# The last turn of a kernel-attention layer turned on TensorE, work moved across the meeting of two stages and inside their turns

### Which function is being tuned?

```python
def gnn0(x, wq, wk, wm, bm):          # wm = adj
    q = einsum('c,bcn->bn', wq, x); k = einsum('c,bcn->bn', wk, x)
    scores = leaky(q[:, None, :] + k[:, :, None], 0.01)
    agg = einsum('bcn,bmn->bcm', x, softmax(scores))
    return relu(einsum('oc,bcm->bom', wm, agg) + bm[None, :, None])

def gnn1(x, support, kernel, bias):   # support = kernel = adj
    return einsum('bnf,nm->bmf', x, support * kernel) + bias

def gnn23(h, mask, W_lang, W_grav, W_V, W_O, gate, log_sigma):   # mask = adj
    z_l = h @ W_lang.T; z_g = h @ W_grav.T; v = h @ W_V.T
    zn = z_l / norm(z_l)
    A_l = relu(zn @ zn^T) * not_eye
    d2 = max(sq + sq^T - 2 z_g @ z_g^T, 0)
    A_g = exp(-d2 / (2 exp(log_sigma)^2)) * not_eye
    K = w * row_normalise(A_l * mask) + (1 - w) * row_normalise(A_g * mask)
    return (K @ v) @ W_O.T

x = layernorm(x + gnn0(x)); x = layernorm(x + gnn1(x))
x = layernorm(x + gnn23(x, layer 2)); x = layernorm(x + gnn23(x, layer 3))
```

### Which lines change?

- First stage: the transpose of `qtop` leaves the middle of the attention, the one of `kexp` goes behind those of `oT`, so that all 13 transposes of a turn stand in one run between the two halves of the hop; `oT` is waited for chunk by chunk. ScalarE makes `oT` ahead of the exponentials, VectorE makes `qmax` later and the first residual ahead of the first `e_max`.
- Where the stages meet: the wait for the first stage's last stores leaves the end of that stage and stands at the head of the second stage's queues of SP, POOL, ACT and DVE, not of PE. The scalars of the layer, the removal of the diagonal from `adj_off` and the split of the first `wvo` move from ahead of the opening's products into them.
- Second stage, each turn: the residuals of the pair before move ahead on DVE (two of them ahead of `half_transposed(1)`, the third ahead of `whole_gram(0)`).
- Last turn (`FINAL`): the Gram matrices are completed by accumulating PE transposes into PSUM, the column norms are spread by PE transposes, the kernel matrix is transposed on PE, and the pair's own attention (`y`) is made in the same turn. Its residual rows are loaded into `x_tr`. No transpose of that turn goes through DRAM.

```diff
+        self.rows_stored = ctx.enter_context(nc.semaphore("l_rows_stored"))
 
...
+        y_stored = coming.rows_stored
...
-            sp.wait_ge(y_stored, 16 * BATCH)
 
...
         @block.gpsimd
         def _(pool):
...
                     hop_high(n - 1)
+                outputs(n)
                 if coming:
                     exponentials(n + 1)
-                outputs(n)
-                if coming:
...
@@ -606,18 +605,18 @@
                 if earlier:
                     hop_row_stats(n - 2, par, 0)
                     hop_row_stats(n - 2, par, 1)
-                if coming:
-                    shifts(n + 1)
                 if before:
                     hop_low(n - 1)
                 denominators(n)
                 if earlier:
                     second_moments(n - 2)
+                if coming:
+                    shifts(n + 1)
                 if before:
                     hop_out(n - 1, 1 - par, 0, earliest)
+                first_residual(n, 0)
                 if coming:
                     e_max(n + 1, 0)
-                first_residual(n, 0)
                 first_residual(n, 1)
                 if coming:
                     e_max(n + 1, 1)
@@ -696,7 +695,6 @@
 
             def attention_out(m, c, coming):
                 if c == 0:
-                    pe.wait_ge(oT_ready, NN * m + NN)
                     if coming:
 
                         pe.wait_ge(y_lo, NN * (m + 1) + NN)
@@ -704,6 +702,7 @@
 
                         pe.wait_ge(s0_ready, NC * m)
                 for i in range(NN):
+                    pe.wait_ge(oT_ready, NN * m + i + 1)
                     ins = nc.tensor.transpose(ring[:, OUT_BANK[c], i * P:(i + 1) * P], oT[:, i, c * P:(c + 1) * P],
                                               ident[:])
                 ins.then_inc(o_full, 1)
@@ -735,15 +734,15 @@
                 attention(n, par, 0)
                 attention(n, par, 1)
                 attention(n, par, 2)
-                if coming:
-                    spread_q(n + 1)
                 attention(n, par, 3)
                 if before:
                     hop(n - 1, 1 - par, 0, coming)
                 if coming:
-                    spread_k(n + 1)
+                    spread_q(n + 1)
                 attention_out(n, 0, coming)
                 attention_out(n, 1, coming)
+                if coming:
+                    spread_k(n + 1)
                 if before:
                     hop(n - 1, 1 - par, 1, coming)
...
-SHORT = BETWEEN
+
+FINAL = ("r0", "k0", "k1", "r1", "v0", "v1", "k2", "k3", "v2", "v3", "h0", "h1", "y0", "y1", "y2", "y3")
...
+    return sum({"k": 0, "c": 0, "d": 0, "r": 0, "y": 0, "a": 3, "b": 3}.get(n[0], 1) for n in names)
...
                 return v2[:, HI, i], v2[:, LO, i]
+            if name[0] == "h":
+                return (kT2[:, h, i].rearrange("p m f -> p (m f)") for h in (HI, LO))
...
         def _(sp):
+            sp.wait_ge(operands.rows_stored, 16 * BATCH)
...
-                step(layer * PAIRS + LAST, LAST - 1, LAST, 1 if more else None, TURNOVER if more else SHORT, layer)
+                if more:
+                    step(layer * PAIRS + LAST, LAST - 1, LAST, 1, TURNOVER, layer)
+            sp.wait_ge(xT_ready, ND * LAYERS * PAIRS)
+            sp.dma_start(x_tr[:], pair_rows(LAST)).then_inc(last_rows, 16)
             for b in range(B):
-                store(LAYERS * PAIRS - 1, LAST, b)
+                store(LAYERS * PAIRS - 2, LAST - 1, b)
+            for b in range(B):
+                store(LAYERS * PAIRS - 1, LAST, b, x_tr)
...
         def _(pool):
+            pool.wait_ge(operands.rows_stored, 16 * BATCH)
...
+                if names is FINAL:
+                    norms(u, 0)
+                    norms(u, 1)
+                    kernel_low(u - 1, 1)
+                    for b in range(B):
+                        row_scales(u - 1, b)
+                    for b in range(B):
+                        pool.wait_ge(y_ready, BC * (u - 1) + NC * (b + 1))
+                        row_scales(u, b)
+                    return
...
-            kernel_low(LAYERS * PAIRS - 1, 1)
-            for b in range(B):
-                row_scales(LAYERS * PAIRS - 1, b)
...
-            layer_scalars(0)
+            act.wait_ge(operands.rows_stored, 16 * BATCH)
             for t in range(ND):
                 x_high(0, 0, t)
-            act.wait_ge(wvo_full, 1)
...
+                if name == "b1":
+                    act.wait_ge(wvo_full, 1)
+                    nc.scalar.activation(wvo2[:, HI], operands.wide[:], ACT.Copy).then_inc(wvo_hi, 1)
+                elif name == "l0":
+                    layer_scalars(0)
...
+                def exps_of_banks(b):
+
+                    act.wait_ge(gram_summed, b + 1)
+                    act.wait_ge(gbias_ready, b + 1)
+                    for i in range(NC * b, NC * (b + 1)):
+                        nc.scalar.activation(t_g[:, i], gram[:, i, 1], ACT.Exp, bias=gbias[:, i:i + 1],
+                                             scale=inv_s2[:]).then_inc(eg_ready, 1)
+
...
+                if names is FINAL:
+                    halves_out(0, 0)
+                    halves_out(0, 1)
+                    halves_out(1, 0)
+                    exps_of_banks(0)
+                    halves_out(1, 1)
+                    kernel_high(u - 1, 1)
+                    exps_of_banks(1)
+                    highs("v0", "v1")
+                    normalise(u - 1, 0)
+                    highs("v2", "v3", "h0", "h1")
+                    normalise(u - 1, 1)
+                    for b in range(B):
+                        normalise(u, b, x_tr)
+                    return
...
-            dve.wait_ge(consts_loaded, 48)
-            layer_scalars(0)
-            for t in range(ND):
-                x_transposed(0, t)
-
-            for c in range(NC):
+            def without_diagonal(c):
                 block_ = adj_off[:, c, c * P:(c + 1) * P]
                 step(nc.vector.tensor_tensor(t_g[:, c, 0:P], block_, ident[:], ALU.mult))
                 step(nc.vector.tensor_tensor(block_, block_, t_g[:, c, 0:P], ALU.subtract))
-            dve.wait_ge(wvo_hi, 1)
-            nc.vector.tensor_tensor(wvo2[:, LO], operands.wide[:], wvo2[:, HI].bitcast(F32),
-                                    ALU.subtract).then_inc(first_vo, 1)
+
+            dve.wait_ge(operands.rows_stored, 16 * BATCH)
+            for t in range(ND):
+                x_transposed(0, t)
+            dve.wait_ge(consts_loaded, 48)
             for name in OPENING:
                 if name[0] in "ab":
                     half_product_low(FIRST, name)
@@ -1303,6 +1340,14 @@
                     mirrored(FIRST, name)
                 else:
                     low(FIRST, name, 1)
+                if name in ("c1", "b1"):
+                    without_diagonal(("c1", "b1").index(name))
+                elif name == "b2":
+                    dve.wait_ge(wvo_hi, 1)
+                    nc.vector.tensor_tensor(wvo2[:, LO], operands.wide[:], wvo2[:, HI].bitcast(F32),
+                                            ALU.subtract).then_inc(first_vo, 1)
+                elif name == "l0":
+                    layer_scalars(0)
...
+                def exp_shifts(b):
+                    of = slice(NC * b, NC * (b + 1))
+                    dve.wait_ge(nsq_ready, BC * u + NC * (b + 1))
+                    nc.vector.tensor_scalar(gbias[:, of], nsq[:, of], inv_s2[:], None, ALU.mult).then_inc(gbias_ready, 1)
+
+                def adjacency_of_bank(b):
+
+                    dve.wait_ge(ring_full, order.filled(f"r{b}"))
+                    bank = order.bank(f"r{b}")
+                    for c in range(NC):
+                        nc.vector.tensor_tensor(t_l[:, NC * b + c], ring[:, bank, 0:C], adj_off[:, c],
+                                                ALU.mult).then_inc(ring_free if c == NC - 1 else last_adjr, 1)
+
+                def cosines_of_banks(b):
+
+                    dve.wait_ge(gram_summed, b + 1)
+                    dve.wait_ge(last_adjr, b + 1)
+                    dve.wait_ge(ring_free, order.filled(f"r{b}"))
+                    for i in range(NC * b, NC * (b + 1)):
+                        dve.wait_ge(eg_ready, BC * u + i + 1)
+                        nc.vector.scalar_tensor_tensor(
+                            out=t_l[:, i], in0=gram[:, i, 0], scalar=0.0, in1=t_l[:, i],
+                            op0=ALU.max, op1=ALU.mult, accum_out=deg[:, b, 0, i - NC * b:i - NC * b + 1]).then_inc(tl_ready, 1)
+
+                def own_residual(i):
+                    name = f"y{i}"
+                    dve.wait_ge(ring_full, order.filled(name))
+                    if i == 0:
+                        dve.wait_ge(last_rows, 16)
+                    nc.vector.tensor_tensor(x_tr[:, i], ring[:, order.bank(name)], x_tr[:, i],
+                                            ALU.add).then_inc(ring_free, 1)
+                    dve.wait_ge(ring_free, order.filled(name))
```

(137 more changed lines are left out.)

### Where does the old version spend its time?

One profiled execution on the slowest core, in us unless ns is written; L12 is line 12 of the kernel. 1 busy time (PEld: TensorE's weight loads), 2 busy tenths in 40 slices (PEclk: granted clock), 3 DMA queues, 4 the chain that ended last, 5 costly groups with the idle time before them and its releaser, 6 DMA issues.

```text
span 1830.5 us, 32309 instructions
## 1 busy us (share of the span) xinstructions
PE 1780.4 (97%) x8984; PEld 1498.1 (82%) x8984; DVE 1493.7 (82%) x4338; ACT 935.4 (51%) x2075; POOL 731.2 (40%) x815
## 2 busy tenths in 40 slices
PE   6999999999999999999999999999999999999994
PEld 6999999997678888888888877678888888888873
DVE  4888888887488888888888876588888888888875
ACT  5787888885344444444444444344444444444432
POOL 5889899896132222233222222222223322222321
PEclk8999999999999999999999999999999999999997
DMA  2333333345366667666666765266766666676644
GB/s 87 116 115 125 115 115 122 109 146 179 82 133 169 167 161 169 170 151 161 168 166 162 168 179 152 75 173 155 165 162 175 156 167 167 162 164 174 156 133 132
DMA packets 440865, 270.21 MB, mean 148 GB/s; under 512 B 288368, under 2 KB 362864, under 8 KB 440816
## 3 DMA queue, kind: packets, MB, share of 16 engines
q1 hardware_dynamic: 440816, 269.63, 56.0%
HBM read 168.83 MB, written 100.73 MB: 147 GB/s over the span
## 4 chain that ended last, share of the span: by engine, by line
PE 60%; DVE 6%; issue 5%; DMA 2%; POOL 1%; ACT 1%; SPq 0%; ACTq 0%; POOLq 0%; DVEq 0%
PE l_ring L1520 23%; PE l_ring L1562 14%; PE wide L1599 12%; PE l_ring L1566 11%; DMA half_blocks<-l_turned 1%; DVE l_turned L1373 1%; PE l_ring L1545 0%; DVE l_v L1239 0%; DVE l_stats L1314 0%; DVE l_uT L1239 0%; SPq L989 0%; DVE l_s L1312 0%; DVE l_turned L1383 0%; DVE l_t_l L1447 0%; DVE l_half L1393 0%
## 5 line engine op out<-in xcount | busy, mean ns | idle before, releaser
L1083 POOL TENSOR_TENSOR l_kT<-l_kT 128x512 fp32r<-128x512 f32 x64 | 82.8, 1294 | 703.1 <-ACT l_kT L1156 703.1
L1520 PE MATMUL l_ring<-l_wvo,l_xT 128*128 128x512 f32 x1536 | 358.5, 389 | 0.0
L1520 PEld LDWEIGHTS l_ring<-l_wvo,l_xT 128*128 128x128 f32 x1536 | 288.2, 188 | 60.0 <-DVE l_v L1239 0.2
L1120 ACT ACTIVATE l_uT<-l_ring 128x512 fp32r<-128x512 f32 x256 | 151.4, 596 | 271.6 <-PE l_ring L1566 271.4
L1599 PE MATMUL wide<-l_uT,l_xT 128*128 128x512 f32 x1024 | 237.4, 389 | 0.0
L1599 PEld LDWEIGHTS wide<-l_uT,l_xT 128*128 128x128 f32 x1024 | 192.1, 188 | 40.1 <-DVE l_uT L1239 0.2
L1239 DVE TENSOR_TENSOR l_uT<-l_ring,l_uT 128x512 fp32r<-128x512 f32 x256 | 168.2, 677 | 66.7 <-ACT l_uT L1120 63.3
L1520 PE MATMUL l_ring<-l_v,l_kT 128*128 128x512 f32 x768 | 187.9, 394 | 17.0 <-issue 11.8
L691 PE MATMUL wide<-a_y,a_e 128*128 128x258 f32 x1536 | 194.0, 285 | 1.9 <-POOL a_e L329 1.9
L691 PEld LDWEIGHTS wide<-a_y,a_e 128*128 128x128 f32 x1536 | 189.3, 191 | 2.5 <-POOL a_e L329 2.5
L1520 PEld LDWEIGHTS l_ring<-l_v,l_kT 128*128 128x128 f32 x768 | 146.3, 191 | 48.5 <-issue 12.2
(11 more groups left out here) (144 smaller groups left out, 3271.5 us busy)
## 6 DMA issues: line engine op xcount, KB each, us to landing
l_x_tr<-out_x SPq DMA_DIRECT2D x128, 256.0 KB, 4.7
half_blocks<-l_turned SPq DMA_DIRECT2D x256, 128.0 KB, 3.2
l_halfT<-half_blocks SPq DMA_DIRECT2D x64, 512.0 KB, 4.6
l_s<-out_x SPq DMA_DIRECT2D x32, 1024.0 KB, 6.5
out_x<-l_s SPq DMA_DIRECT2D x64, 512.0 KB, 4.9
a_x_in<-in_x SPq DMA_DIRECT2D x32, 512.0 KB, 3.2
a_x_res<-in_x SPq DMA_DIRECT2D x32, 512.0 KB, 4.1
out_x<-a_yout SPq DMA_DIRECT2D x32, 512.0 KB, 2.8
```

The lines of the kernel that those rows point to most:

```text
L1083: nc.gpsimd.tensor_tensor(lo, kT[:, b].rearrange("p q x t -> p x q t"), hi.bitcast(F32), ALU.subtract).then_inc(kT_ready, 1)
L1120: nc.scalar.activation(target(name, par)[HI], ring[:, order.bank(name)], ACT.Copy).then_inc(hi_ready, 1)
L1520: ins = nc.tensor.matmul(ring[:, bank], lhs(l, k), rhs(r, k), start=(n == 0), stop=(n == 3 * len(ks) - 1))
```

### How fast was the old version?

| | value |
|---|---|
| time, median of 3 runs | 1830.46 us (1828.04 to 1831.96) |
| the profiled execution | 1832.27 us; span 1830.5 us |
| PE busy | 1780.4 us (97%) |
| DVE / ACT / POOL busy | 1493.7 (82%) / 935.4 (51%) / 731.2 us (40%) |
| PE busy in 430 to 470 us (the stages meet) | 35.94 of 40 us |
| PE busy in 490 to 1770 us | 1276.84 of 1280 us |
| PE busy in 1795 to 1830.5 us | 10.63 of 35.5 us, granted clock 0.68 |

### What was predicted before the run?

Up to the last turn the kernel was taken as bound by TensorE, so only its waits or its own work count. 1830.5 - 15 - 3 - 1 = 1811.5, say 1812 us, between 1804 and 1821.

### Did it help?

Change in run time: +0.36%.

The changed kernel took 1836.15 us (median of 8 runs, 1833.72 to 1839.72) against 1829.86 us for the kernel before (8 runs, 1826.04 to 1833.82): ratio 1.0036, 95% interval 1.0022 to 1.0049. It is 6.3 us slower; 1812 us had been forecast, with 1821 as the upper bound.

A forecast was written before the change was run, and what follows sets the result against it.

The forecast's parts named there:

- The last turn: Tail of the kernel: 24 products and some 28 transposes move into the turn, with 2.5 us for stalls; gain 15 us.
- Where the stages meet: Between the stages: TensorE's 1.17 us barrier wait shrinks and its 2.28 us wait for VectorE's low parts goes; gain 3 us.
- The second stage's residuals: Second-stage turns: residuals move under a saturated TensorE; gain nothing, perhaps 1 us.
- The first stage's turn: First-stage turns: leaving the attention whole saves about 0.1 us, later `kexp` transposes nearly cancel it; gain 1 us over 29 turns.
- The strongest way to the other side: First stage: `e_max` about 0.9 us later, GpSimd behind, 29 turns each 0.8 us longer; about 1835 us, chance of slower 0.05.

### Why was the prediction wrong?

The main cause of the measured outcome: the new order of the first stage starts each turn's first exponential chunk 1.3 us later behind the hop. The chunk, `e_max(0)`, is the VectorE instruction that makes the first quarter of the next batch's attention weights. From it a loop leads over ScalarE, GpSimd and VectorE back to TensorE's next hop. Only 0.5 us of the delay was absorbed there, and the turn went from 13.28 to 14.03 us, some 22 us over some 30 turns. It outweighs what the rest of the change gains: with the first stage alone put back to its old order, the kernel took 1814.1 us against 1831.8 for the kernel before, where the whole change took 1836.15 against 1829.86.

**The last turn: right.** The prediction took 15 us off the tail, by putting the last pair's 24 products and some 28 transposes in the turn itself at the pace of the rows, plus 2.5 us of stalls. From the start of the last turn's Gram products to the end the traces show 58.0 us before and 42.4 us after, 15.6 us less. The 28 transposes took 3.1 us, where 2.9 had been forecast; TensorE's one listed wait in the turn is 1.15 us, and from the last product to the end are 8.6 us instead of 7.9, so small misses largely offset each other. TensorE's waits of 11.82 and 5.15 us are gone, and its clock stays up as well: the group of 12 products behind the 11.82 us of idling took 4.47 us, with the granted clock at 0.68 of full speed over that kernel's last 35.5 us, while the 24 products that end the changed kernel took 5.78 us and the clock over the last 39.2 us was 0.95.

**Where the stages meet: right.** It forecast 3 us. The barrier's wait fell from 1.17 to 0.33 us, and the opening, up to the first Gram product, from 37.7 to 35.1 us: 3.4 us together.

**The second stage's residuals: right in the sum.** Nothing or 1 us had been forecast for moving them ahead under a saturated TensorE. From the first Gram product to those of the last turn it is 0.4 us less, of 1271.6. A gain and a loss lie under it. Up to the last `g` projections ahead of the last turn (from 1763.18 us in the kernel before, from 1781.22 in the changed one) the stretch is 1.6 us shorter, and these projections take 1.3 us longer, with TensorE waiting 2.16 us for VectorE in them, where 0.22 us was listed before. VectorE idles 3.06 us shortly before; the profile names nothing that it waits for, and no run tried the residuals alone, so the causes of both stay open.

**The first stage's turn: wrong, and this step alone turned the result.** The prediction said that only what TensorE waits for, or its own work, counts, that the transposes' savings and costs nearly cancel, and gave 1 us of gain over 29 turns. The turns lost some 23 us instead. On TensorE's own queue the sum was not far off: from hop 0 to hop 1, the two halves of the hop, there were 2.95 us before (255.21 to 258.16) and 3.08 us after (254.11 to 257.19), while some 0.1 us was saved by no longer interrupting the attention. But the sum priced an instruction's place by what it costs TensorE and left out who waits for its result. In the kernel before, VectorE starts `e_max(0)` 2.23 us behind hop 0, and the next hop 0 follows 11.03 us behind that:

```profile
255.21 1.56 PE L727 MATMUL a_ring<-a_s,a_hop 128*128 128x512 f32 x6
257.44 0.81 DVE L536 TENSOR_SCALAR a_e<-a_kbank,a_eb,a_ea 128x512 f32<-128x512 f32 x1
268.47 1.61 PE L727 MATMUL a_ring<-a_s,a_hop 128*128 128x512 f32 x6
```

The new order can't start `e_max(0)` before `q`'s transpose (behind hop 0), `qmax`, `kexp`, the eight transposes of `oT` and the four of `kexp`, at 3.54 us. The rest of the loop shrank by 0.5 us (10.51 instead of 11.03), and the difference of 0.8 us is the growth of the turn. Two such parts always add up to the turn; what counts is by how much the second can shrink. GpSimd's rows show it, the kernel before first and the changed one behind it:

```profile
259.10 1.30 POOL L329 TENSOR_TENSOR a_e<-a_e,a_e 128x512 fp32r<-128x512 f32 x1
264.56 1.30 POOL L329 TENSOR_TENSOR a_e<-a_e,a_e 128x512 fp32r<-128x512 f32 x1 [0.34 <-ACT a_e L409]
265.83 0.20 POOL L336 TENSOR_TENSOR a_ve<-a_mv,a_eps 128x2 f32<-128x2 f32 x1
259.20 1.29 POOL L329 TENSOR_TENSOR a_e<-a_e,a_e 128x512 fp32r<-128x512 f32 x1 [1.08 <-ACT a_e L409]
261.72 3.83 POOL L329 TENSOR_TENSOR a_e<-a_e,a_e 128x512 fp32r<-128x512 f32 x3
265.50 0.20 POOL L336 TENSOR_TENSOR a_ve<-a_mv,a_eps 128x2 f32<-128x2 f32 x1
```

From `e_max(0)` to GpSimd's first split (the low part of a chunk) there were 1.66 us and are 1.55; from there to the first instruction behind the four splits 6.73 and 6.30, mostly since the idle 0.34 us ahead of the last split is gone; and from there to the next hop 0 2.64 and 2.66. So most of what the loop could give back stood as idle time in the timeline of the kernel before, and it was far less than the delay.

| kernel | e_max(0) behind hop 0 | hop 0 behind e_max(0) | mean turn | time |
|---|---|---|---|---|
| before | 2.23 | 11.03 | 13.28 | 1829.86 |
| changed | 3.54 | 10.51 | 14.03 | 1836.15 |
| changed, first stage as before | 2.21 | 11.05 | 13.28 | 1814.1 |
| before, residual ahead of e_max(0) on VectorE | 3.61 | 10.48 | 14.07 | 1853.95 |
| before, kexp's transposes behind oT's | 3.87 | 10.95 | 14.77 | 1877.3 |

The first two columns are from one turn near 255 us of each trace; they add up to that turn's length, which is within 0.1 us of the mean. Each of the last two kernels has one swap on one engine, and each delays `e_max(0)` by more than 1.3 us: they cost 22 and 45 us against the 1831.84 us of their own comparison. The second costs more than the whole change, its turn being 0.77 us longer than the changed kernel's. Of these, 0.33 us lie ahead of the chunk: TensorE idles 0.56 us for `oT` in front of the transposes, which the changed kernel, where ScalarE makes `oT` first, does not. The other 0.44 us lie behind it: VectorE idled 1.58 us for `kbank` with both residuals still to do behind the chunk; in the changed kernel one residual is made in that time, and the idle time ahead of the chunk is 0.24 us:

```profile
256.67 0.74 DVE L549 SCALAR_TENSOR_TENSOR a_s<-a_ring,a_nbm,a_x_res 128x512 f32<-128x512 f32 x1
257.65 0.81 DVE L535 TENSOR_SCALAR a_e<-a_kbank,a_eb,a_ea 128x512 f32<-128x512 f32 x1 [0.24 <-PE a_kbank L681]
```

VectorE's new order is harmful by itself (the swap alone cost 22 us); that it softens the harm of TensorE's is read from these idle times, and no run tried it apart. Nor did a run try ScalarE's new order or `q`'s new place alone. ScalarE's delays nothing in the trace: its last `oT` chunk ends at 256.04 us, ahead of the end of `qmax` at 256.15, for which the first instruction of its exponentials (L397) waits:

```profile
255.86 0.29 DVE L526 TENSOR_REDUCE a_qmax<-a_kbank 128x1 f32<-128x128 f32 x1 [1.25 <-PE a_kbank L675]
256.19 0.30 ACT L397 ACTIVATE a_kpos<-a_qk,a_qmax 128x4 f32<-128x4 f32 x1
```

`q`'s place behind hop 0 holds the chunk about as long as `oT`'s transposes do: by the same trace `kexp` is ready at 256.72 us, 0.06 us ahead of its own transposes.

**The strongest way to the other side: named, with a price that came true and too small a chance.** The prediction told of it in one sentence: `e_max` 0.9 us later, GpSimd behind, 0.8 us a turn, 23 us in 29 turns. The traces show 22.2 us up to the first product of the second stage, although the barrier's wait there is 0.8 us shorter: 23 us in the turns. That the price fits so well is in part luck: the delay was 1.3 us and not 0.9, and the loop absorbed 0.5 us of it and not 0.1. The chance was put at 0.05, although the delay could be counted in the timeline just as the tail's gain was. The account of who falls behind was too narrow as well. GpSimd isn't short of time in all (305.05 us busy of 360 in the changed kernel, less than before); it waits longer for its first split and then makes the others back to back. Making the LayerNorm scale `rstd` ahead of GpSimd's last split, which took away TensorE's wait for `hop_low` (the hop's low operand), made the changed kernel 8 us slower still (1844.6 against 1836.15 us, each against its own comparison at 1829.5 and 1829.9): the last attention chunk then waited 0.28 us for the split. Two ways round the loop, over GpSimd to the hop and over VectorE to the projections and the attention, are about equally long by these waits. Which of the two is longer was not settled; no run shortened both.

**What the waits and the busy share hid.** TensorE's listed waits for VectorE in the changed first stage are 6.5 and 3.3 us, of 22 lost. From the first projection product to the first of the attention there were 2.89 us before (259.64 to 262.53) and 3.40 us in the changed kernel (258.64 to 262.04): 0.5 us lost, where 0.26 us is listed. The Trainium skill, "Perfetto Trace Analysis", section "Tensor Engine Instruction (MATMUL, LD_WEIGHTS)", says that the end of a matmul is estimated by the profiler and not observed. The trace fits with that: start-to-start times carry the loss, and the busy times take in about half of it here. Taking the largest listed wait away, by letting VectorE empty the PSUM bank (`hop_out(1)`) ahead of the second chunk, left the turn at 14.04 us and the kernel at 1837.5 us; other waits, of 6.1 and 5.7 us, stood in its place.

### What carries over to other kernels?

Before an instruction is moved later in a saturated engine's queue, look up who reads its result, and follow the way from there to the same engine's next turn. The idle and waiting time on that way is its slack; delay beyond it is paid in every turn, here 1.3 us less 0.5 us. A 97% busy share says neither that the engine alone sets the pace nor how much slack the others have; count instructions in a fixed stretch and compare starts. Bundle changes to different stages only if each can be timed alone: here a gain of 17.7 us went in with a loss of 22 us.

### What did the runs show of the hardware?

In the changed kernel's last turn one VectorE instruction on 128x2 elements took 1.20 us while GpSimd split a 128x512 chunk, and 0.16 us when the same line ran for the other batch with GpSimd idle (timeline of the changed kernel):

```profile
1802.65 1.28 POOL L1092 TENSOR_TENSOR l_kT<-l_kT 128x512 fp32r<-128x512 f32 x1 [1.87 <-ACT l_kT L1176]
1802.75 1.20 DVE L1517 TENSOR_TENSOR l_deg<-l_deg,l_rn 128x2 f32<-128x2 f32 x1
1812.61 0.16 DVE L1517 TENSOR_TENSOR l_deg<-l_deg,l_rn 128x2 f32<-128x2 f32 x1
```

It starts 0.10 us behind GpSimd's instruction and ends at 1803.95, 0.02 us behind its end. The Trainium skill, "SBUF — State Buffer", section "Who interferes with whom", says that a VectorE instruction with both inputs in SBUF contends with GpSimd's reads for a shared port, and that the later one is held until the first has finished. This row agrees: VectorE lost 1.04 us. It happened in one of this line's 64 runs (median 0.16 us), and again, with 1.20 us, in the kernel with the first stage put back.
